# Last inverse transform with the constant matrix stationary, its rows loaded in two parts, and the normalised image's source kept in HBM

### What does this kernel compute?

```python
def reference(x, ...):
    # layer 0: x + dynamic 7x7 depthwise convolution of group-normed x
    x = x + _L0_conv_ref(_gn(x), ...)             # x: (16, 512, 64, 64) f32
    # layer 1: spectral convolution on the first and the last 64 rows of axis 1
    x = x + _L1_conv_ref(_gn(x), weights1, weights2)
    return x

def _L1_conv_ref(x, weights1, weights2):
    ...
    x_ft = jnp.fft.fft2(x.astype(jnp.complex64))
    out1 = jnp.einsum('bixy,ioxy->boxy', x_ft[:, :m1, :m2, :], w1)
    out2 = jnp.einsum('bixy,ioxy->boxy', x_ft[:, -m1:, :m2, :], w2)
    pad = jnp.zeros((b, s1 - 2 * m1, m2, out_ch), dtype=jnp.complex64)
    out_ft = jnp.concatenate([out1, pad, out2], axis=1)
    return jnp.real(jnp.fft.ifft2(out_ft)).astype(jnp.float32)
```

### What does the change do?

The last product takes `gh` as the stationary operand, with frequency rows of two images on its 128 partitions, and 512 pixels (8 channels of 64 w) as the moving one. For that the data lies in SBUF as (image pair half, frequency row) on the partitions and (w, channel) along them, in the space of `conv.bands`. It is loaded from `cols` in two parts: the first, rows of the first 14 pairs, when pair 14 is stored, once the last band has been expanded; the second after the last pair's store. The output keeps the (image, h) layout, so the input that is added is the image as `forward` had it: it is copied from SBUF to `kept` in HBM before the normalisation overwrites it, and read back from there. The host's channel order is changed to fit. The additions run on contiguous PSUM and SBUF, and the output is stored in four parts. The turned results sit in another order in `t_ps`.

```diff
@@ -147,6 +147,7 @@
 WRING = 5
 MIX_TAIL = 3
 MIX_LEAD = 1
+ROWS_SPLIT = KPAIRS - MIX_TAIL
 KG = 4
 
 
@@ -885,7 +886,7 @@
             schedule(None, step, pieces, PE_AT)
 
 
-def forward(nc, conv, spectral, spec, consts):
+def forward(nc, conv, spectral, spec, kept, consts):
 
     with ExitStack() as ctx:
         def sb(name, shape):
@@ -920,6 +921,7 @@
         w_done = sem("w_done")
         xh_done = sem("xh_done")
         spec_out = sem("spec_out")
+        y_kept = sem("y_kept")
         dve_step = sem("f_dve_step")
         passed = sem("f_passed")
         PAIRS = IMGS // 2
@@ -945,7 +947,10 @@
                         spectral.load_image(sp, conv, IMGS - 1)
 
             for b in range(PAIRS):
-                for place in ("pair", "mean", "var"):
+                steps("pair", b)
+                sp.wait_ge(img_in[b], 32 * T)
+                sp.dma_start(kept[b], img[:, b].rearrange("p c w -> p (c w)")).then_inc(y_kept, 16)
+                for place in ("mean", "var"):
                     steps(place, b)
                 for i in range(NH):
                     steps("rows", b, i)
@@ -1023,6 +1028,7 @@
                 settle()
                 done(v.tensor_tensor(rstd[:], rstd[:], newt[:], ALU.mult))
                 settle()
+                dve.wait_ge(y_kept, 16 * (b + 1))
                 for g in range(SGRP):
                     part = flat[:, size * g:size * (g + 1)]
                     v.tensor_scalar(part, part, mean[:, g:g + 1], rstd[:, g:g + 1], ALU.subtract, ALU.mult).then_inc(s_norm, 1)
@@ -1114,7 +1120,7 @@
                 steps("after", b)
 
 
-def mix(nc, conv, spectral, spec, cols, consts):
+def mix(nc, conv, spectral, spec, kept, cols, rows, rows_in, consts):
 
 
 
@@ -1199,11 +1205,21 @@
 
             def store(p):
                 sp.wait_ge(c_copied, p + 1)
-                rows = zt[:, p % 2, 0:BO * nk(p)].rearrange("p (k x) -> p k x", x=BO)
-                sp.dma_start(cols[:, 2 * p:2 * p + nk(p), :], rows[0:W]).then_inc(z_out[p % 2], 16)
+                z = zt[:, p % 2, 0:BO * nk(p)].rearrange("p (k x) -> p k x", x=BO)
+                sp.dma_start(cols[:, 2 * p:2 * p + nk(p), :], z[0:W]).then_inc(z_out[p % 2], 16)
                 if im_rows(p):
                     row, first, count = im_rows(p)
-                    sp.dma_start(cols[:, row:row + count, :], rows[W:2 * W, first:first + count]).then_inc(z_out[p % 2], 16)
+                    sp.dma_start(cols[:, row:row + count, :], z[W:2 * W, first:first + count]).then_inc(z_out[p % 2], 16)
+
+            def load_rows(first, p):
+
+                lo = 2 * first
+                for k in range(2):
+                    sp.wait_ge(z_out[k], z_count(p - (p - k) % 2))
+                for lo, hi in ((2 * first, 2 * p + nk(p)), (H // 2 + 2 * first if first else HALFK, min(H // 2 + 2 * p + 2, H))):
+                    for i in range(2):
+                        src = cols[:, lo:hi, P * i:P * (i + 1)].rearrange("w r c -> r w c")
+                        sp.dma_start(rows[H * i + lo:H * i + hi], src).then_inc(rows_in, 16)
 
             sp.dma_start(gw[:], consts["gw"]).then_inc(consts_in, 16)
             sp.dma_start(ident[:], consts["ident"]).then_inc(consts_in, 16)
@@ -1222,8 +1238,10 @@
                     steps(step_at(p))
                 if p:
                     store(p - 1)
-            for k in range(2):
-                sp.wait_ge(z_out[k], z_count(KPAIRS - 1 - (KPAIRS - 1 - k) % 2))
+                if p == ROWS_SPLIT + 1:
+                    sp.wait_ge(conv.expanded, 2 * NSTEP)
+                    load_rows(0, ROWS_SPLIT - 1)
+            load_rows(ROWS_SPLIT, KPAIRS - 1)
             conv.wait_stores(sp, NSTEP)
 
         @block.gpsimd
...
@@ -1317,8 +1335,7 @@
                             spectral.load_weights(act, kx + WRING)
                         elif kx % WRING >= 3:
                             b = kx % WRING - 3
-                            act.dma_start(spectral.weights[kx % WRING], pair_rows(spectral.y_blk, b)
-                                          ).then_inc(spectral.pair_in[b], 16)
+                            act.dma_start(spectral.weights[kx % WRING], kept[b]).then_inc(spectral.pair_in[b], 16)
                 if p:
                     inverse_out(p - 1)
                 if p < KPAIRS:
@@ -1358,9 +1375,10 @@
                 pe.wait_ge(u_copied, 2 * p + 2)
                 if p:
                     pe.wait_ge(t_copied, p)
-                rows = FCH * nk(p)
+                used = FCH * nk(p)
                 for b in range(IMGS):
-                    ins = nc.tensor.transpose(t_ps[:, P * b:P * b + rows], yc[0:rows, p % 2, b, :], ident[0:rows, 0:rows])
+                    at = P * (b % 2 * 2 + b // 2)
+                    ins = nc.tensor.transpose(t_ps[:, at:at + used], yc[0:used, p % 2, b, :], ident[0:used, 0:used])
                 ins.then_inc(t_done, 1)
 
             def inverse(p):
@@ -1394,12 +1412,7 @@
                     conv.products(pe, n, 1)
 
 
-def pair_rows(t, b):
-
-    return t[2 * b:2 * b + 2].rearrange("i s p f -> (i s p f)").rearrange("(c n) -> c n", n=HW)
-
-
-def backward(nc, xb, xb_in, cols, out_blk, consts):
+def backward(nc, xb, xb_in, rows, rows_in, out_blk, consts):
 
     with ExitStack() as ctx:
         def sb(name, shape):
@@ -1409,59 +1422,52 @@
             return ctx.enter_context(nc.semaphore(name))
 
         PAIRS = IMGS // 2
-        PARTS = 4
-        COLS = W // 2 // PARTS
-        zb = sb("zb", [P, 2, W // 2, P])
+        CH = NB // W
+        ND = FCH // CH
+        STORES = 2
         gh = sb("gh", [P, P])
         ps = [ctx.enter_context(nc.psum_tensor(f"d_ps{i}", [P, NB], F32)) for i in range(4)]
         consts_in = sem("b_consts_in")
-        zb_in = [[sem(f"zb_in{b}_{i}") for i in range(PARTS)] for b in range(PAIRS)]
         d_done = sem("d_done")
         added = sem("added")
         out_stored = sem("out_stored")
-        ND = W // 2 // 4
 
         block = ctx.enter_context(nc.Block())
 
         @block.sync
         def _(sp):
             sp.dma_start(gh[:], consts["gh"]).then_inc(consts_in, 16)
-            for b in range(PAIRS):
-                src = cols[:, :, P * b:P * (b + 1)].rearrange("(u v) r c -> v r u c", v=2)
-                for i in range(PARTS):
-                    part = slice(COLS * i, COLS * (i + 1))
-                    for v in range(2):
-                        sp.dma_start(zb[H * v:H * (v + 1), b, part], src[v, :, part]).then_inc(zb_in[b][i], 16)
 
         @block.tensor
         def _(pe):
             pe.wait_ge(consts_in, 16)
+            pe.wait_ge(rows_in, 16 * 8)
             for b in range(PAIRS):
                 for i in range(ND):
-                    pe.wait_ge(zb_in[b][PARTS * i // ND], 32)
-                    if b * ND + i >= 4:
-                        pe.wait_ge(added, b * ND + i - 3)
-                    for j in range(4):
-                        ins = nc.tensor.matmul(ps[i % 4][:, P * j:P * (j + 1)], zb[:, b, 4 * i + j, :], gh[:], start=True, stop=True)
-                    ins.then_inc(d_done, 1)
+                    n = b * ND + i
+                    if n >= 4:
+                        pe.wait_ge(added, n - 3)
+                    part = rows[:, :, FCH * b + CH * i:FCH * b + CH * (i + 1)].rearrange("p w c -> p c w")
+                    nc.tensor.matmul(ps[n % 4][:], gh[:], part, start=True, stop=True).then_inc(d_done, 1)
 
         @block.vector
         def _(dve):
             for b in range(PAIRS):
                 dve.wait_ge(xb_in[b], 16)
-                img = xb[b].rearrange("p (e k w) -> p w k e", e=EROWS, w=W)
                 for i in range(ND):
-                    dve.wait_ge(d_done, b * ND + i + 1)
-                    px = img[:, 8 * i:8 * i + 8]
-                    nc.vector.tensor_tensor(px, ps[i % 4][:].rearrange("p (w k e) -> p w k e", w=8, e=EROWS), px, ALU.add
-                                            ).then_inc(added, 1)
+                    n = b * ND + i
+                    dve.wait_ge(d_done, n + 1)
+                    px = xb[b][:, NB * i:NB * (i + 1)]
+                    nc.vector.tensor_tensor(px, ps[n % 4][:], px, ALU.add).then_inc(added, 1)
 
         @block.scalar
         def _(act):
-            for b in range(PAIRS):
-                act.wait_ge(added, b * ND + ND)
-                act.dma_start(pair_rows(out_blk, b), xb[b]).then_inc(out_stored, 16)
-            act.wait_ge(out_stored, 16 * PAIRS)
+            size = HW // STORES
+            for n in range(PAIRS * STORES):
+                b, part = n // STORES, slice(size * (n % STORES), size * (n % STORES + 1))
+                act.wait_ge(added, ND // STORES * (n + 1))
+                act.dma_start(out_blk[b, :, part], xb[b][:, part]).then_inc(out_stored, 16)
+            act.wait_ge(out_stored, 16 * PAIRS * STORES)
 
 
 def layer0_constants():
@@ -1505,7 +1511,7 @@
     rows[HALFK:] = -2 * sin[1:HALFK - 1]
     rows /= 2 * HW
     gh = np.zeros((2, H, 2, H))
```

(24 more changed lines are left out.)

### Where does the old version spend its time?

One profiled execution on the slowest core, in us unless ns is written; L12 is line 12 of the kernel. 1 busy time (PEld: TensorE's weight loads), 2 busy tenths in 40 slices (PEclk: granted clock), 3 DMA queues, 4 the chain that ended last, 5 costly groups with the idle time before them and its releaser, 6 DMA issues. The chain is left out here.

```text
span 1061.3 us, 18908 instructions; the slowest of 8 cores (1032.3 to 1061.3 us)
## 1 busy us (share of the span) xinstructions
PE 703.5 (66%) x8282; PEld 354.6 (33%) x8282; DVE 348.5 (33%) x662; ACT 271.9 (26%) x275; POOL 189.1 (18%) x326
## 2 busy tenths in 40 slices
PE   0176586657863765977876397497777777677754
PEld 0042341114310113321233164173444444443554
DVE  3532541435521335431114411512223222221234
ACT  0011003223232213253134264254233232231100
POOL 2000002123112113041133122322211111020000
PEclk9997688878985987888888699698889888986786
DMA  8977638872485771335494744445999999988677
GB/s 230 241 226 229 246 102 155 244 248 57 140 163 145 252 240 44 132 94 181 147 213 151 182 164 142 81 135 171 287 328 314 300 320 307 322 260 285 227 125 217
DMA packets 110193, 213.49 MB, mean 201 GB/s; under 512 B 57440, under 2 KB 71648, under 8 KB 98720
## 3 DMA queue, kind: packets, MB, share of 16 engines
q1 hardware_dynamic: 105504, 145.18, 49.5%
q10 hardware_dynamic: 4608, 67.11, 18.7%
HBM read 181.26 MB, written 31.00 MB: 200 GB/s over the span
## 5 line engine op out<-in xcount | busy, mean ns | idle before, releaser
L282 PE MATMUL conv_ps<-xs,ws 128*32 128x512 f32 x2048 | 284.4, 684 | 17.7 <-DMA ident<-in_ident 7.3
L265 DVE COPY xs<-xs 64x2512 f32<-64x2512 f32 x64 | 96.7, 1511 | 379.9 <-ACT xs L248 379.4
L248 ACT COPY xs<-xs 32x2516 f32<-32x2516 f32 x64 | 146.4, 2288 | 239.8 <-POOL xs L226 239.1
L221 POOL TENSOR_TENSOR xs<-xs,rowrim 32x512 f32<-32x512 f32 x64 | 68.3, 1067 | 624.7 <-DMA xs<-in_x_steps 624.7
L830 PE MATMUL taps_ps<-x_t,e_t 128*64 128x512 f32 x256 | 80.6, 753 | 84.6 <-DMA x_t<-in_x_turned 66.9
L282 PEld LDWEIGHTS conv_ps<-xs,ws 128*32 128x32 f32 x2048 | 63.1, 121 | 185.0 <-issue 174.4
L238 POOL TENSOR_TENSOR ws<-bands,ch_mask 128x256 f32<-128x256 f32 x128 | 81.7, 655 | 123.9 <-DMA bands<-band 123.9
L576 DVE BATCH_NORM_STATS2 stats<-xt 128x6 f32<-128x512 f32 x128 | 77.4, 678 | 58.4 <-DMA xt<-in_x_pix 58.0
L1341 PE MATMUL m_ps<-xt,xr 128*32 128x64 f32 x3328 | 66.9, 243 | 26.6 <-issue 26.4
L257 ACT ACTIVATE stage<-conv_ps,cbias 128x512 f32<-128x512 f32 x64 | 43.9, 686 | 135.7 <-PE conv_ps L282 135.2
L1341 PEld LDWEIGHTS m_ps<-xt,xr 128*32 128x32 f32 x3328 | 61.5, 126 | 41.9 <-issue 41.8
(11 more groups left out here) (123 smaller groups left out, 542.9 us busy)
## 6 DMA issues: line engine op xcount, KB each, us to landing
xt<-in_wts ACTq DMA_DIRECT2D x22, 2048.0 KB, 13.4
xt<-in_x_pix SPq DMA_DIRECT2D x64, 512.0 KB, 10.2
x_t<-in_x_turned SPq DMA_DIRECT2D x32, 1024.0 KB, 7.5
xs<-in_x_steps SPq DMA_DIRECT2D x64, 315.0 KB, 4.2
y_rest<-stage SPq DMA_DIRECT2D x48, 256.0 KB, 4.1
wk<-in_wts ACTq DMA_DIRECT2D x6, 2048.0 KB, 10.3
xt<-in_wts SPq DMA_DIRECT2D x4, 2048.0 KB, 8.3
spec<-xh SPq DMA_DIRECT2D x2, 2112.0 KB, 7.1
```

The lines of the kernel that those rows point to most:

```text
L221: self.nc.gpsimd.tensor_tensor(rows, rows, self.rowrim[0:QP, img, quads].unsqueeze(3).broadcast_to([QP, QUADS, 2, W]), ALU.add).then_inc(s ...
L248: self.nc.scalar.copy(self.xs[QP:2 * QP, n % XR, :, 0:ERUN - 1], self.xs[0:QP, n % XR, :, 1:ERUN]).then_inc(self.copied, 1)
L265: self.nc.vector.tensor_copy(self.xs[2 * QP:4 * QP, n % XR, :, 0:ERUN - 2], self.xs[0:2 * QP, n % XR, :, 2:ERUN]).then_inc(self.shifted, 1)
L282: ins = self.nc.tensor.matmul(self.ps[n % 2][QP * q:QP * (q + 1), :], lhs, rhs, start=s == 0 and jq == 0, stop=s == 1 and jq == JQ - 1)
```

### What were the times without the change?

| what | us |
|---|---|
| median of 3 runs | 1063.55 |
| lowest, highest | 1060.26, 1068.71 |
| span of the profiled execution, slowest core | 1061.3 |
| spans of the 8 cores | 1032.3 to 1061.3 |

### What happened to the run time?

The edit cost 3.9% of the run time.

The changed kernel takes 1104.64 us (median of 4 runs, 1101.08 to 1106.58); the kernel before took 1062.35 us in the same comparison. The ratio is 1.0394, with a 95% interval of 1.0349 to 1.0438: slower by 42 us. The forecast was 1066 us, between 1051 and 1078.

The account below looks back on a forecast made before the run. The last stage was taken as bound by its loads, then a PE and DVE chain, then the output store. Sum: 1063.5, less 2 for that stage, plus 4.5 for the image store, gives 1066 us, range 1051 to 1078.

Parts of the forecast that it names:

- the early rows would win back much of the lost overlap: Last stage: 55 of 64 rows load early, PE starts at about 1036; lost overlap eats most of it, gain 2 us.
- the loads run at 195 GB/s whatever their shape: Last stage's loads: 3.6 MB early in about 18.5 us, to about 1029; 0.6 MB more in 3 us.
- the stores would be held up behind the early load: Last two cols stores, wanted at 1014 and 1017, are issued behind the early rows; the second part waits for them.
- a product of 512 columns takes 1.13 us: Last stage on PE: 16 groups at 1.13 us, as the 512-wide product took, are 18 us.
- storing the image costs 4.5 us: First pair in forward: normalising waits for two 2 MB transfers at about 400 GB/s, to near 609.5; 4.5 us more.
- the second pair's store costs nothing: Second pair in forward: more work lies between, so nothing was counted for its image store.
- additions on contiguous data keep up: Last stage: a contiguous addition takes under 0.75 us and keeps up with the products; only the last one counts.
- the smaller last store helps: End of the kernel: the last output store is half as large, 4.6 us instead of 6.7 us.

### Why was the prediction wrong?

The forecast was no measurable change (1066 us); the kernel took 1104.6 us, against 1062.4 before. The main cause of the 42 us is TensorE's wait ahead of the last stage: from the last inverse copy to the first product 38.7 us instead of 8.4 us, means of the 8 cores, 30.3 of the 42.0 us by which the mean span grew. The kernel before began with the first eighth of the data and loaded the rest under the products; now every product needs all rows.

**That the early rows would win back much of the lost overlap: wrong, 20 us of the miss.** The forecast had the first product 19 us after the last inverse copy, at 1036 us. (It set this against 1020 us for the kernel before; that is when its loads were issued, and its first product came at 1025.3.) It assumed that the loads run at 195 GB/s whatever their shape: the first until 12 us after the last copy, the second in 3 us. The first load moved some 155 GB/s and then 119, and the small stores behind it had landed only 20.2 us after the last copy (slowest core). The second load, 5 and 4 rows at a time, moved 36 GB/s and took 18 us in place of 3: 15 of the 20 us. That the stores would be held up behind the early load was foreseen, and right; the sizes were not. With all 64 rows in a single load after the last store the wait was 29.1 us and the kernel took 1087.7 us. So the split made the wait 9.6 us longer in place of saving any; the rest of that gain lies in stages ahead of the wait, and its cause is open.

**Why the small load is slow.** With the second load's bytes, source, pieces and transfers unchanged, but its rows written to partitions 12 apart (of another tensor) instead of neighbouring ones, the wait fell to 29.8 us and the time to 1090.1 us, with the same quarter of the DMA engines busy. Rows sent one by one kept all 16 engines busy for most of the stretch, and moved 30 GB/s; groups of 16 rows kept them busy at 85 GB/s. So for this load the limit is how neighbouring partitions take data in, and a busy DMA share can hide it. The Trainium skill (SBUF — State Buffer, "Door 1: The DMA port swizzle") says that four neighbouring partitions, and the four that lie 32 further, share one of 16 ports, and gives 27.6 GB/s for partitions 0 to 3 and 196 GB/s for 0 to 63; the runs agree, with 30 GB/s for single ones and 177 to 195 GB/s for 64. By the same section the 5 and 4 rows of one half (28 to 32, 60 to 63) lie on two ports, eight of the nine rows on one, which no run here shows by itself.

The Trainium skill also says (DMA: Bandwidth & Descriptors, "Why a DMA increments its semaphore by 16 and not by 1") that a transfer is spread over the largest number of engines, up to 16, that divides the slowest dimension of its source and of its destination. The busy shares agree, 0.27 with 5 and 4 rows and nearly full with single ones, but in the second load this was not what cost the time. In the first load it may have been a part: its 28-row transfers kept the engines busy and moved some 155 GB/s, the 27-row ones moved 119 with a busy share of 0.71, and no run tells partitions from engines there.

**That a product of 512 columns takes 1.13 us, as in the mixing stage, so 18 us in all: wrong, about 10 us of the miss.** The 16 products took 27.8 us, 1.72 us each at full clock. The additions did not hold them up: each waited about 1.0 us for its product. In the mixing stage the moving operand lies side by side; here it steps by 512 bytes from element to element. With a contiguous operand of the same size they came every 0.86 us, first to last product took 15.0 instead of 25.9 us, and the kernel 1093.6 us. At the granted clock of 0.50 (1.2 GHz) the contiguous form needed 0.85 us for a pass and the stepped one 0.86, at 1.00 (2.4 GHz) 0.43 and 0.86; so the step takes away what the higher clock gives. The Trainium skill (SBUF — State Buffer, "Door 1: The DMA port swizzle", the note on cachelines) says that reads which leave a line of 16 bytes each time pay a penalty; at 1.00 the two runs agree, at 0.50 they show none.

**That storing the image costs 4.5 us: the right mechanism, sized too small.** The store shared the DMA engines with a 2 MB weight load issued just before it, and normalising waited 7.1 us for it on the slowest core. The forecast counted two transfers at about 400 GB/s; with 1.4 MB of other transfers among them the rate was 327 GB/s, and normalising began 15.9 us after the issue of the weight load, not 12.4. Without the store, first statistics to mixing took 6.8 us less. The median of the whole kernel fell by 14 us, the mean span of the cores by 8.6, and what lies beyond the 6.8 is open. That the second pair's store costs nothing was right: normalising waited for a store once, on every core.

**That additions on contiguous data keep up, and the smaller last store helps: right.** An addition took 0.69 us instead of about 1.26, and 5.0 us passed from the start of the last one to the end instead of 8.2. But the products now come 1.72 us apart, and an addition of 1.26 us would have kept up with them too.

**The sum.** 20 us for the wait, 10 for the products and 3 for the image store make 33 of the 38.6 us missed. Another 3 us are the growth of two earlier stretches (1.8 and 1.1), which is within what such stretches differ by between runs, and the remaining 3 us are not traced: the stretches are means of the cores, the time is that of the slowest.

### What carries over to other kernels?

Cost a DMA by the partitions it writes as well as by its bytes: a late load of a few neighbouring partitions ran at 36 GB/s where one of 64 ran at 195, so its 0.6 MB took the 18 us in which, by an estimate at 195 GB/s, 3.5 MB would have come in. An early load in front of small stores that the next step waits for has to be counted with the delay it gives them. Before exchanging the stationary and the moving operand, look at the step of the new moving one: with 512 bytes between f32 elements it ran at half rate at full clock, and the products took 25.9 us where the old form, partly waiting for loads, had taken 22.3.

### What did the runs show of the hardware?

- The rate of 512-byte pieces into SBUF rose with the number of neighbouring partitions: 30 GB/s for one at a time, 85 for 16, some 155 for 28, 177 to 195 for 64, all with the DMA engines 9 tenths and more busy. The 27-row transfers (119 GB/s, busy share 0.71) stand apart.
- Nine rows of each half in the same four transfers averaged 36 GB/s into neighbouring partitions and ran at 80 to 110 into partitions 12 apart, with a busy share of 0.27 and 0.25.
- A f32 pass of 512 columns took 0.86 us with a step of 512 bytes, at a granted clock of 0.50 and of 1.00; with contiguous elements 0.85 us at 0.50 and 0.43 us at 1.00 (two passes in 0.86 us).
- The sync engine spent 15.56 us issuing four transfers (7040 pieces) and 7.22 us on the next small store; in the variant without an early load the last store took 0.45 us.
